# Masked attention: the mask added in PSUM by TensorE, the maximum subtracted by VectorE

## The edit

The mask tile `low` is stored in bfloat16, and TensorE adds it to the scores in PSUM, by a product of the identity in bfloat16 with the mask for each of the two banks. VectorE takes the maximum out of PSUM and subtracts it out of PSUM into SBUF, and gives the PSUM banks back after that. GpSimd no longer takes part. The scale of the scores moves into ScalarE's exponential.

```diff
@@ -2693,7 +2693,7 @@
 def masked_attention(core, routes, next_weights, context, mask, w_q, b_q, w_k, b_k, w_v, b_v, w_o, b_o):
 
 
-    nc, X, ps, ident = core.nc, core.X, core.ps, core.ident
+    nc, X, ps, ident, ident16 = core.nc, core.X, core.ps, core.ident, core.ident16
     H = 16
     HD = D // H
     HPC = P // HD
@@ -2710,7 +2710,7 @@
         c_rows, cT = sb("c_rows", [P, CT, D]), sb("cT", [P, DC, KEYS])
         bq_col, bk_col = sb("bq_col", [P, DC]), sb("bk_col", [P, DC])
         bv_row, bo_row = sb("bv_row", [P, D]), sb("bo_row", [P, D])
-        mask8, low = sb("mask8", [P, NT, SK], U8), sb("low", [P, NT, SK])
+        mask8, low = sb("mask8", [P, NT, SK], U8), sb("low", [P, NT, SK], BF16)
         own_head = sb("own_head", [P, HPC])
         own_half = sb("own_half", [P, 2])
         kT = sb("kT", [P, DC, KEYS])
@@ -2730,7 +2730,7 @@
         rows_kept, bias_added = sem("rows_kept"), sem("bias_added")
         shift = sb("shift", [P, TT])
         root_made, root_used = sem("root_made"), sem("root_used")
-        sc_full, sc_taken, top_made, less_top, powers = (sem(n) for n in ("sc_full", "sc_taken", "top_made", "less_top", "powers"))
+        sc_full, sc_taken, less_top, powers, low_made = (sem(n) for n in ("sc_full", "sc_taken", "less_top", "powers", "low_made"))
         pT_full, pT_out, av_full, o_made = (sem(n) for n in ("pT_full", "pT_out", "av_full", "o_made"))
         oT_full, oT_out, out_full, out_done = (sem(n) for n in ("oT_full", "oT_out", "out_full", "out_done"))
 
@@ -2788,21 +2788,12 @@
                     seq = X[:, bass.ds(b * TT, TT), :]
                     nc.gpsimd.tensor_tensor(seq, seq, bo_row[:].unsqueeze(1).broadcast_to([P, TT, D]), ALU.add).then_inc(bias_added, 1)
 
-                def less_maximum(t):
-                    pool.wait_ge(top_made, 1)
-                    pool.sem_inc(top_made, -1)
-                    nc.gpsimd.tensor_tensor(s[:, t % 2], s[:, t % 2], top[:, t % 2].unsqueeze(2).broadcast_to([P, H, SK]),
-                                            ALU.subtract).then_inc(less_top, 1)
-
                 pool.wait_ge(loaded, 16 * LOADS)
                 add_bias(0)
-                less_maximum(0)
-                less_maximum(1)
                 routes.choose(pool, 2)
                 routes.fetch(pool, range(2))
                 with pool.Fori(0, B - 1) as b:
                     for t in range(TT):
-                        less_maximum(t)
                         if t == 1:
                             add_bias(b + 1)
                         if t == 2:
@@ -2810,9 +2801,6 @@
                             routes.fetch(pool, (0,))
                         if t == 3:
                             routes.fetch(pool, (1,))
-                less_maximum(2)
-                less_maximum(3)
-
             @block.tensor
             def _(pe):
                 pe.wait_ge(kv_loaded, 16 * KV_LOADS)
@@ -2847,8 +2835,11 @@
 
                 def scores(b, t):
                     for c in range(DC):
-                        last = nc.tensor.matmul(ps[:, SC + c, :], qT[:, c, t * P:(t + 1) * P],
-                                                k_blocks[:, c, :, bass.ds(b * SK, SK)], start=True, stop=True)
+                        nc.tensor.matmul(ps[:, SC + c, :], qT[:, c, t * P:(t + 1) * P],
+                                         k_blocks[:, c, :, bass.ds(b * SK, SK)], start=True, stop=False)
+                    for c in range(DC):
+                        last = nc.tensor.matmul(ps[:, SC + c, :].rearrange("p (h k) -> p h k", k=SK), ident16[:],
+                                                low[:, bass.ds(b * TT + t, 1), :].broadcast_to([P, HPC, SK]), start=False, stop=True)
                     last.then_inc(sc_full, 1)
 
                 def turn_weights(t):
@@ -2928,6 +2919,8 @@
 
                 pe.wait_ge(v_out, B // 2)
                 pe.sem_inc(v_out, -(B // 2))
+                pe.wait_ge(low_made, 1)
+                pe.sem_inc(low_made, -1)
                 scores(0, 0)
                 pe.wait_ge(sc_taken, 1)
                 pe.sem_inc(sc_taken, -1)
@@ -2964,7 +2957,7 @@
                     act.wait_ge(less_top, 1)
                     act.sem_inc(less_top, -1)
                     flat = s[:, t % 2].rearrange("p h k -> p (h k)")
-                    nc.scalar.activation(flat, flat, ACT.Exp).then_inc(powers, 1)
+                    nc.scalar.activation(flat, flat, ACT.Exp, scale=HD ** -0.5).then_inc(powers, 1)
 
                 def outputs_out():
                     act.wait_ge(oT_full, 1)
@@ -3046,7 +3039,7 @@
                     nc.vector.tensor_scalar(v_blocks[:, :, :, 2 * HD + j], v_blocks[:, :, :, 2 * HD + j], own_half[:, j:j + 1],
                                             None, ALU.mult)
                 dve.wait_ge(loaded, 16 * LOADS)
-                nc.vector.tensor_scalar(low[:], mask8[:], -1e15, None, ALU.mult)
+                nc.vector.tensor_scalar(low[:], mask8[:], -1e15, None, ALU.mult).then_inc(low_made, 1)
 
                 def root(steps):
 
@@ -3060,12 +3053,12 @@
 
                     dve.wait_ge(sc_full, 1)
                     dve.sem_inc(sc_full, -1)
-                    nc.vector.scalar_tensor_tensor(
-                        out=s[:, t % 2], in0=ps[:, SC:SC + 2, :].rearrange("p b (h k) -> p (b h) k", k=SK),
-                        scalar=HD ** -0.5, in1=low[:, bass.ds(b * TT + t, 1), :].broadcast_to([P, H, SK]),
-                        op0=ALU.mult, op1=ALU.add).then_inc(sc_taken, 1)
+                    rows = ps[:, SC:SC + 2, :].rearrange("p b (h k) -> p (b h) k", k=SK)
+                    nc.vector.tensor_reduce(top[:, t % 2], rows, AX.X, ALU.max)
                     dve.drain()
-                    nc.vector.tensor_reduce(top[:, t % 2], s[:, t % 2], AX.X, ALU.max).then_inc(top_made, 1)
+                    nc.vector.tensor_tensor(s[:, t % 2], rows, top[:, t % 2].unsqueeze(2).broadcast_to([P, H, SK]),
+                                            ALU.subtract).then_inc(less_top, 1)
+                    dve.drain().then_inc(sc_taken, 1)
 
                 def outputs():
 
```

## The computation

```python
def _L1_xattn_ref(queries, keys, values, mask, Wq, bq, Wk, bk, Wv, bv, Wo, bo):
    ...
    q = split_heads(queries @ Wq + bq)
    k = split_heads(keys @ Wk + bk)
    v = split_heads(values @ Wv + bv)
    scores = jnp.einsum('bhqd,bhkd->bhqk', q, k) / jnp.sqrt(jnp.float32(HD))
    scores = jnp.where(mask, jnp.float32(-1000000000000000.0), scores)
    attn = jax.nn.softmax(scores, axis=-1)
    ctx = jnp.einsum('bhqk,bhkd->bhqd', attn, v)
    ctx = ctx.transpose(0, 2, 1, 3).reshape(b, sq, d)
    return ctx @ Wo + bo
...
x = x + _L1_xattn_ref(_layernorm(x, axis=-1), ctx_1024, ctx_1024, mask, ...)
```

## Baseline

| what | before |
|---|---|
| time, median of 3 runs (lowest to highest) | 2017.07 us (2006.48 to 2020.03) |
| the profiled execution: time, span | 2017.01 us, 2015.2 us |
| busy over the span: TensorE, VectorE, ScalarE, GpSimd | 81%, 73%, 62%, 44% |
| 1684 to 1716 us, in the steady part of masked attention: TensorE, VectorE, ScalarE, GpSimd busy | 29.27, 25.91, 14.19, 18.13 of 32 us |
| the same stretch, granted TensorE clock | 0.95 |

### One profiled run, no edit

One profiled execution on the slowest core, in us unless ns is written; L12 is line 12 of the kernel. 1 busy time (PEld: TensorE's weight loads), 2 busy tenths in 40 slices (PEclk: granted clock), 3 DMA queues, 4 the chain that ended last, 5 costly groups with the idle time before them and its releaser, 6 DMA issues. The chain is left out here.

```text
span 2015.2 us, 40570 instructions
## 1 busy us (share of the span) xinstructions
PE 1628.0 (81%) x13654; PEld 1057.4 (52%) x13654; DVE 1474.3 (73%) x3107; ACT 1240.3 (62%) x2331; POOL 896.5 (44%) x884
## 2 busy tenths in 40 slices
PE   3889999999999999998499997223564699896777
PEld 1456666666666656565367775122332466665433
DVE  6887878888787878787533677686782777876865
ACT  2677777777777777777134675544784444444745
POOL 0546677676767677676200000037443456552000
PEclk9999999999999999999768898655776799996799
DMA  7222323233232323232302230245013202221002
GB/s 211 56 57 59 74 57 75 61 71 71 60 72 59 74 58 75 56 75 54 105 15 84 84 111 16 96 154 188 11 42 87 89 27 39 35 28 22 1 13 72
DMA packets 171124, 135.69 MB, mean 67 GB/s; under 512 B 82259, under 2 KB 153782, under 8 KB 170678
## 3 DMA queue, kind: packets, MB, share of 16 engines
q1 hardware_dynamic: 165558, 118.59, 22.5%
q0 software_dynamic: 5376, 14.69, 3.7%
HBM read 61.92 MB, written 12.58 MB: 37 GB/s over the span
## 5 line engine op out<-in xcount | busy, mean ns | idle before, releaser
L983 POOL TENSOR_TENSOR a_ops<-a_ident_down,a_top 64x256 f16<-64x256 f32 x256 | 255.4, 998 | 309.1 <-DVE a_top L765 299.0
L765 DVE TENSOR_REDUCE a_top<-ps 128x2 f32<-128x1024 f32 x256 | 312.3, 1220 | 106.2 <-DVEq L764 106.0
L620 ACT ACTIVATE a_p_hi<-ps 128x512 f16<-128x512 f32 x512 | 314.6, 614 | 78.3 <-ACTq L618 78.2
L621 ACT ACTIVATE a_probs<-ps 128x512 f32<-128x512 f32 x512 | 320.2, 625 | 0.0
L994 POOL TENSOR_TENSOR a_p_lo<-a_probs,a_p_hi 128x1024 f16<-128x1024 f32 x128 | 272.3, 2127 | 22.4 <-issue 9.1
L494 PE MATMUL ps<-a_ops 128*128 128x512 f16 x512 | 195.1, 381 | 19.7 <-PEq L489 18.1
L514 PE MATMUL ps<-a_v_hi,a_p_hi 128*128 128x65 f16 x2048 | 203.0, 196 | 3.2 <-PEq L507 3.2
L517 PE MATMUL ps<-a_v_lo,a_p_hi 128*128 128x64 f16 x2048 | 203.0, 194 | 0.0
L518 PE MATMUL ps<-a_v_hi,a_p_lo 128*128 128x65 f16 x2048 | 202.9, 195 | 0.0
L514 PEld LDWEIGHTS ps<-a_v_hi,a_p_hi 128*128 128x128 f16 x2048 | 189.9, 99 | 18.5 <-issue 5.0
L517 PEld LDWEIGHTS ps<-a_v_lo,a_p_hi 128*128 128x128 f16 x2048 | 189.0, 99 | 14.4 <-issue 0.8
(11 more groups left out here) (533 smaller groups left out, 3738.7 us busy)
## 6 DMA issues: line engine op xcount, KB each, us to landing
a_ops<-a_qk SPq DMA_DIRECT2D x384, 128.0 KB, 2.4
f_w<-in_L_ffn_W_dram SPq DMA_DIRECT2D x16, 1024.0 KB, 7.9
a_qd<-a_qk SPq DMA_DIRECT2D x128, 64.0 KB, 2.3
g_stage<-in_L_attn_gp_w_dram SPq DMA_DIRECT2D x8, 1024.0 KB, 6.4
X<-in_x_dram SPq DMA_DIRECT2D x8, 512.0 KB, 10.0
expert_rows<-gate_u SPq DMA_DIRECT2D x8, 512.0 KB, 2.8
g_stage<-in_L_attn_dp_w_dram SPq DMA_DIRECT2D x8, 512.0 KB, 7.8
expert_out<-e_c_out SPq DMA_DIRECT2D x8, 512.0 KB, 2.9
```

The source lines that it names most:

```text
L620: nc.scalar.activation(p_hi[:, h % 2, k, :], scores, ACT.Exp, bias=PROBS_UP, scale=score_scale)
L621: nc.scalar.activation(probs[:, h % 2, k, :], scores, ACT.Exp, bias=PROBS_UP, scale=score_scale).then_inc(powers_made, 1)
L765: nc.vector.tensor_reduce(top[:, c % 2, 2 * pair:2 * pair + 2], ps[:, ROW:ROW + 2, :], AX.X, ALU.max).then_inc(row_taken, 1)
L983: made = nc.gpsimd.tensor_tensor(ops[other, c % 2, i, B_Q, part * HALF:(part + 1) * HALF].rearrange("p (j q) -> p j q", q=HD), ident_down[ ...
```

## Measured

Change in run time: +1.2%.

The changed kernel took 2037.26 us (median of 4 runs, 2035.31 to 2045.88), beside 2012.55 us for the kernel before in its four runs: a ratio of 1.0121, 95% interval 1.0085 to 1.0156. It is slower by 17 to 31 us.

A forecast was written before the change was run, and what follows sets the result against it. TensorE and VectorE were taken to set masked attention's pace in turns; products 1.0 us, a little more at the lower clock, and drains 0.3 us made about 1.3 us a sequence, 10 us over eight: 2026 us, likely 2012 to 2038.

The forecast's parts named there:

- TensorE's clock: Last rival in the experiments: TensorE's granted clock after its wait carries the loss by itself; no chance given.
- the drain's price: VectorE's closing drain after its subtraction: perhaps 0.15 us a tile, 0.3 us a sequence in VectorE's half.
- The products: Two 512-column products a tile on TensorE: 0.5 us a tile, paid in two tiles of TensorE's half, 1.0 us.
- VectorE's half: Part of a four-tile masked attention sequence where VectorE has a backlog and TensorE waits, so TensorE has room for the products.
- GpSimd's pass: GpSimd's subtraction in masked attention, 1906 ns a tile, runs two tiles ahead; removing it takes nothing off the path.
- VectorE's two passes: A 1218 ns pass and 1220 ns maximum exchanged for a 1220 ns maximum out of PSUM and a 1.2 us subtraction.
- The late return of the score banks: The score buffer is given back later, but TensorE asks for it later still; no cost was put on it.
- The way to the other side: VectorE's small operations undisturbed, TensorE's clock kept up: 3 us a sequence back, near 2003 us; faster by over 1%: 0.06.
- a steadier clock: Second half of the way to the other side: a shorter wait of TensorE keeps its clock up.

## Afterwards

### Why the prediction had the direction and not the size

The change made the kernel slower by 1.21% (0.85 to 1.56%), 2037.26 us beside 2012.55 us. The forecast was 2026 us, within 2012 to 2038: some 9 us slower, where the medians moved 24.7 us. It gave a loss of over 1% a chance of only 0.13, and the measured median lies 0.74 us inside the upper bound, less than the runs of the changed kernel differ among themselves (2035.31 to 2045.88 us); that the range held owes something to luck. In the traces the masked attention stage grew by 17.7 us. A sequence of it, four tiles of 128 rows, took 33.41 us instead of 31.14, 2.27 us more, where the forecast had 1.3.

**The main cause** is two new pieces on a chain that alternates between TensorE and VectorE in each tile: VectorE's drain after the subtraction, and TensorE's two products with the identity. With the drain taken out of the changed kernel it took 2022.39 us, with the products taken out 2027.32 us, with both out 2015.74 us, beside 2016.98 us for the kernel before in the same comparison. The drain alone, put into the kernel before, made it 2027.44 us. So the drain is worth 10 to 15 us and the products 7 to 10 us. The upper figure of each is taken from the 2037.26 us of the earlier comparison, in which the kernel before was 4 us quicker; within the later one the drain is worth 10.5 us in the kernel before and 11.6 us in the changed kernel without products, and the products 6.7 us without the drain. In the traces the drain alone adds 1.20 us to a sequence and the products alone 1.14 us, together about the 2.27 us of the change. TensorE's clock does not explain the loss: over 210 us of the stage the granted clock was 0.95 before and 0.96 after.

**The step that failed is the drain's price.** The forecast put it at perhaps 0.15 us a tile and counted two tiles a sequence, 0.3 us. It measured 0.45 us: before, VectorE's addition to the rows, behind the maximum, started 0.09 us before that pass ended; after, it started 0.36 us behind the end of the subtraction. It is paid in three tiles of four: added alone to the kernel before, the drain lengthened the first, third and fourth tile of a sequence by 0.32, 0.35 and 0.52 us and the second by nothing, where VectorE waits over 2 us for TensorE's weighted values anyway. That is 1.20 us a sequence.

What makes this drain dear can be read off the traces. The drain between the maximum and the subtraction leaves only 0.07 us, and one after the reciprocal 0.11 us, and behind both stands an operation with nothing to wait for and a fixed address. Behind the dear drain stand a wait on a semaphore and its decrement and, inside the loop over the sequences, an addition whose row is chosen by the loop's counter. In the changed kernel's first and last sequences, which are written outside the loop, the gap was 0.24 to 0.25 us; inside the loop it was 0.35 to 0.39 us. The statistics of the rows, which stand behind another drain, wait for no semaphore and take their row by the same counter, start 0.09 to 0.10 us behind their predecessor outside the loop and 0.18 to 0.19 us inside it. So an estimate from these gaps is 0.09 us for the drain, 0.1 us for the counter's row and some 0.15 us for the semaphores, the release among them. Without the drain the addition started 0.09 us before the long pass ended, in the loop and outside it, so these steps seem to be dealt with while that pass still runs. No run took one of them away alone.

**The products were sized well and put in the wrong tiles.** The forecast took 0.5 us a tile, two tiles a sequence, and said that TensorE had room for the others in VectorE's half. The trace shows 0.43 us for two; the Trainium skill, in "TensorE: Matmul & The Clock Gate", section "Back-to-back issue gap", gives 2.4 columns a nanosecond and 2.5 ns more for an isolated product at the full clock, 216 ns for 512 columns, and this trace agrees, with 215 ns each. A sequence grew by 1.14 us with the products alone (30.63 to 31.77), near the forecast of 1.0 and a little more. That the sum agreed is partly luck, as it came from other tiles: the second, third and fourth paid 0.42, 0.43 and 0.21 us, and the first 0.08 us, less than its own changes from one sequence to another. In the third tile VectorE had reached its maximum before the scores were there, and waited 0.53 us for the products to end. The room was in TensorE's total, not in the time from the quotient to the next maximum.

**What held.** GpSimd's pass, 1.9 us a tile, was off the path: with neither drain nor products, so with that pass gone and VectorE subtracting in its place, the kernel took 2015.74 us against 2016.98 us, a ratio of 0.9988 (0.9966 to 1.0010). VectorE's two passes were exchanged at par, 1218 and 1220 ns for 1225 ns each. The late return of the score banks cost nothing in the steady part: in the trace of the change TensorE shows no wait ahead of its score products from 1620 to 1830 us, and with the release moved to the drain behind the reciprocal, where they come back later still, the kernel took 2022.39 us.

**The way to the other side** was that VectorE's small operations, undisturbed by GpSimd, and a steadier clock would give back 3 us a sequence. The first half happened for the costliest of them: an operation on 128x4 elements fell from 563 to 169 ns on average, and the addition of the fetched rows from 648 to 477 ns. Before, from 1620 to 1830 us, these were:

```profile
L2146 DVE SCALAR_TENSOR_TENSOR X<-b_got,m_share,X 128x256 f32 (+1 forms) x52 | 30.7, 648 | 0.0
...
L124 DVE TENSOR_TENSOR x_ln_tmp<-x_ln_rstd 128x4 f32<-128x4 f32 x21 | 11.8, 563 | 1.0
```

The Trainium skill, in "SBUF — State Buffer", section "Who interferes with whom", says that a VectorE instruction with two SBUF inputs contends with a GpSimd instruction that reads SBUF; these two have such inputs, and the trace agrees. But many of those operations lie where VectorE then waits for TensorE, so most of the time went into that wait; with neither drain nor products a sequence was 0.5 us shorter than before, not 3 us. The second half did not: TensorE's wait stayed 2.15 us, and after it the score products took 3.66 us in one sequence and 1.98 us in another. The sequence without a slow clock took 32.07 us, still more than the 31.14 us of before; the others took 33.6 to 33.8 us.

Left open: of the stage's 17.7 us, 3.1 us lie ahead of its first quotient, in the first two tiles, which have little to overlap with. With the drain out this quotient came 2.4 us later than before, with the products out 0.4 us, with both out 2.0 us, in one trace each; no order can be made of that.

### What to carry to other kernels

Price a drain by what stands behind it: here the gap was 0.07 to 0.11 us ahead of an operation with a fixed address and nothing to wait for, 0.24 to 0.25 us with a semaphore's wait and decrement between, and 0.35 to 0.39 us where the operation's row was also chosen by a loop's counter. Put a release on a drain that is followed by an operation with no wait, or on one that is there already. Here moving it from behind the subtraction to behind the reciprocal took the kernel from 2037.26 to 2022.39 us. Where two engines hand each tile to and fro, spare time in an engine's total is no room for new work; ask whether it lies between the other engine's last result and its next request. And work taken off an engine that nobody waits for, here 1.9 us a tile of GpSimd, need buy nothing: without the drain and the products the kernel stayed within 0.4% of before, even though one of VectorE's small operations became three times as fast.

### What the hardware showed unasked

TensorE's granted clock after a wait of 2.15 us was at its lower level in some sequences and not in others of the same execution. These are the stretches of the score products in two sequences of the kernel after (span and busy times of the engines, then the granted clock, DMA share, GB/s):

```profile
1705.95:1707.77 1.82, 1.82 (x5) 0.77 (x5) 1.10 (x8) 1.34 (x3) 0.00 (x0) 1.00 1.01 97
1738.02:1741.51 3.49, 3.49 (x5) 1.32 (x5) 1.10 (x8) 3.01 (x6) 0.00 (x0) 0.51 0.82 67
```

A granted clock of 1.00 is 2.4 GHz, and 0.51 is nearly all at 1.2 GHz; TensorE had waited 2.15 us ahead of both. In the kernel without the products the granted clock was 0.53 after a wait of 0.77 us in one place and 1.00 after one of 0.80 us in another. Where the fall lands matters as much as that it comes: in that trace a sequence in which it came in the fourth tile, beside VectorE's work, took 30.7 us, like one without a fall, and the two in which it came in the first tile took 32.1 and 32.3 us.
